# The tail of an expert lookup and the layer norm and projections behind it: fewer ScalarE one-hots, halved scatter, interleaved norm

## What was changed

For the last tile ScalarE makes 9 one-hots and VectorE 23. The norm of the first two quarters is taken up before and behind the scatter of tile 6: centre ahead of it, squares between the parts of the weights, variance and `ln_back` behind it, and ScalarE copies the turned weights of tile 7 ahead of the compacting of tile 6. The scatter of tile 7 comes in two halves of 16 groups with the third quarter's centre between them; its activation and its products with `up` come in two halves as well (`activate_half`, `up_half`), with the third quarter's `ln_back` between the halves of the products. The projections of the first half of the tokens are put between the steps of the norm's last quarter, in other banks of PSUM. The norm's functions take the bank as an argument.

```diff
 ACT_B = 14
+ACT_B_LAST = 9
+HALVES = 2
+ROT_BANKS = ((0, 4, 6, 0), (4, 6, 0, 2))
...
-        def ln_centre(pe, c, x):
-            pe.matmul(B[:, 2 * c, 0:Q], L["centre"][:, :], quarter(x, c), start=True, stop=True) \
+        def ln_centre(pe, c, x, bank=None):
+            pe.matmul(B[:, 2 * c if bank is None else bank, 0:Q], L["centre"][:, :], quarter(x, c), start=True, stop=True) \
               .then_inc(sem("ln_centred"), 1)
 
-        def ln_variance(pe, n, c):
+        def ln_variance(pe, n, c, bank=None):
             pe.wait_ge(sem("ln_squared"), 4 * n + c + 1)
-            spread(pe, "mean", sq, c * Q, SEQ, 2 * c + 1).then_inc(sem("ln_variance"), 1)
-
-        def ln_back(pe, n, c):
+            if bank is not None:
+                pe.wait_ge(sem("ln_out"), 4 * n + c + 1)
+            spread(pe, "mean", sq, c * Q, SEQ, 2 * c + 1 if bank is None else bank).then_inc(sem("ln_variance"), 1)
...
-            def weight_parts(n, b):
+            def first_parts(n, b):
                 act.wait_ge(sem("pk_weights"), n + 1)
                 act.activation(b["x4b"][:, 0, :], b["wn"][:, :, :].rearrange("p h c -> p (h c)"), ACT.Copy) \
                    .then_inc(sem("pk_part0"), 1)
+
+            def second_parts(n, b):
                 act.wait_ge(sem("pk_rem"), n + 1)
                 act.activation(b["x4b"][:, 1, :], b["rem"][:, :, :].rearrange("p h c -> p (h c)"), ACT.Copy) \
                    .then_inc(sem("pk_part1"), 1)
 
-            def b_onehots(i):
+            def weight_parts(n, b):
+                first_parts(n, b)
+                second_parts(n, b)
+
+            def b_onehots(i, act_b=ACT_B):
 
                 n = width(i)
                 at, m = COLS["minus"][0], BLOCKS * QUAD * n
                 act.wait_ge(sem("pk_ab"), i * 3 + 3)
-                for b in range(ACT_B):
+                for b in range(act_b):
                     last = act.activation(far[:, b, 0:m], eb[:, 0:m], ACT.Abs, bias=cols[0:BLOCK, at + b:at + b + 1])
                 last.then_inc(sem("pk_far"), 1)
                 act.wait_ge(sem("pk_far"), i + 1)
-                for b in range(ACT_B):
+                for b in range(act_b):
                     last = act.activation(bt(n)[:, :, :, b, :],
                                           far[:, b, 0:m].rearrange("p (c j g) -> p c j g", c=BLOCKS, j=QUAD),
                                           ACT.Relu, scale=-1.0, bias=1.0)
...
-                weight_parts(nth(i), pk)
+                if more:
+                    weight_parts(nth(i), pk)
...
             act_tile(NT - 1, 2, False)
+            warm(act, ACT.Sqrt, LN_BLOCK)
+            first_parts(nth(NT - 1), pk)
+            ln_square(act, LN_BLOCK, 0, 0)
+            second_parts(nth(NT - 1), pk)
+            ln_square(act, LN_BLOCK, 1, 1)
+            ln_deviation(act, LN_BLOCK, 0, 0)
+            ln_deviation(act, LN_BLOCK, 1, 1)
+            transposed_out(NT - 1)
             compact(NT - 2)
-            transposed_out(NT - 1)
-            b_onehots(NT - 1)
-
-            warm(act, ACT.Sqrt, LN_BLOCK)
-            for c in range(2):
-                ln_square(act, LN_BLOCK, c)
-            for c in range(2):
-                ln_deviation(act, LN_BLOCK, c)
-
-
+            b_onehots(NT - 1, ACT_B_LAST)
             for c in range(2, 4):
-                ln_square(act, LN_BLOCK, c)
-            for c in range(2, 4):
-                ln_deviation(act, LN_BLOCK, c)
+                ln_square(act, LN_BLOCK, c, c)
+                ln_deviation(act, LN_BLOCK, c, c)
...
-            def pk_scatter(i):
+            def pk_scatter(i, first=0, end=None):
 
                 n = width(i)
+                end = n if end is None else end
                 pe.wait_ge(sem("pk_bt"), i + 1)
                 pe.wait_ge(sem("pk_bt_act"), i + 1)
                 pe.wait_ge(sem("pk_aw"), i + 1)
-                for g in range(n):
+                for g in range(first, end):
...
+            def up_half(half):
+
+                g = slice(half * GROUPS // HALVES, (half + 1) * GROUPS // HALVES)
+                out = B[:, 4, 0:QUAD * GROUPS].rearrange("p (j g) -> p j g", j=QUAD)[:, :, g]
+                pe.wait_ge(sem("pk_wg"), NT + half)
+                for a in range(EA):
+                    for q in range(PARTS):
+                        last = pe.matmul(out, L["up"][:, a, :], wg[:, :, g, a, q], start=(a == 0 and q == 0),
+                                         stop=(a == EA - 1 and q == PARTS - 1))
+                last.then_inc(sem("pk_out"), 1)
+
+            def qkv(hf, k):
+
+                for q in range(2):
+                    at = (2 * hf + q) * Q
+                    last = pe.matmul(B[:, ROT_BANKS[hf][k] + q, 0:Q], L["qkv"][:, k, :], x2[:, at:at + Q],
+                                     start=True, stop=True)
+                last.then_inc(sem("rot_linear"), 1)
...
-            pe_tile(NT - 1, 2, False)
+
+            pk_turn(NT - 2)
+            pk_up(NT - 3)
+            pe.wait_ge(sem("pk_s1"), nth(NT - 1) + 1)
+            pe.wait_ge(sem("pk_h"), -(-HALF // TILE) + 1)
+            for c in range(2):
+                ln_centre(pe, c, h, c)
+            pk_scatter(NT - 2)
+            for c in range(2):
+                ln_variance(pe, LN_BLOCK, c, c)
             pk_turn(NT - 1)
-
-            pe.wait_ge(sem("pk_h"), -(-HALF // TILE) + 1)
-            ln_centre(pe, 0, h)
+            for c in range(2):
+                ln_back(pe, LN_BLOCK, c, c)
             pk_up(NT - 2)
+            pk_scatter(NT - 1, 0, GROUPS // 2)
+            pe.wait_ge(sem("pk_h"), NT)
             pe.wait_ge(sem("pk_xt"), NT)
-            ln_centre(pe, 1, h)
-            ln_variance(pe, LN_BLOCK, 0)
-            pk_scatter(NT - 1)
-            pe.wait_ge(sem("pk_h"), NT)
-            ln_variance(pe, LN_BLOCK, 1)
-            for c in range(2):
-                ln_back(pe, LN_BLOCK, c)
-            pk_up(NT - 1, 4)
-
+            ln_centre(pe, 2, h, 2)
+            pk_scatter(NT - 1, GROUPS // 2, GROUPS)
+            ln_variance(pe, LN_BLOCK, 2, 2)
+            up_half(0)
+            ln_back(pe, LN_BLOCK, 2, 2)
+            up_half(1)
 
             pe.wait_ge(sem("pk_h"), NT + 1)
-            for c in range(2, 4):
-                ln_centre(pe, c, h)
-            for c in range(2, 4):
-                ln_variance(pe, LN_BLOCK, c)
-            for c in range(2, 4):
-                ln_back(pe, LN_BLOCK, c)
+            ln_centre(pe, 3, h, 3)
             loaded(pe, "qkv")
             pe.wait_ge(sem("ln_done"), 4 * LN_BLOCK + 2)
-            for hf in range(2):
-                for k in range(4):
-                    if hf:
-                        pe.wait_ge(sem("rot_parts"), k + 1)
-                    elif k == 2:
-                        pe.wait_ge(sem("ln_done"), 4 * LN_BLOCK + 4)
-                    for q in range(2):
-                        at = (2 * hf + q) * Q
-                        last = pe.matmul(B[:, 2 * k + q, 0:Q], L["qkv"][:, k, :], x2[:, at:at + Q],
-                                         start=True, stop=True)
-                    last.then_inc(sem("rot_linear"), 1)
+            qkv(0, 0)
+            ln_variance(pe, LN_BLOCK, 3, 3)
+            qkv(0, 1)
+            qkv(0, 2)
+            ln_back(pe, LN_BLOCK, 3, 3)
+            pe.wait_ge(sem("rot_parts"), 1)
+            qkv(0, 3)
+            pe.wait_ge(sem("ln_done"), 4 * LN_BLOCK + 4)
+            for k in range(4):
+                pe.wait_ge(sem("rot_parts"), min(k + 2, 4))
+                qkv(1, k)
             for g in range(4):
-                pe.wait_ge(sem("rot_parts"), 4 + 2 + g // 2 + 1)
+                pe.wait_ge(sem("rot_parts"), 4 + g // 2 + 1)
...
+            pe.wait_ge(sem("rot_parts"), 8)
             at_scores(0, 0)
...
-            def onehots(i):
+            def onehots(i, act_b=ACT_B):
                 n = width(i)
                 m = BLOCKS * QUAD * n
                 dve.wait_ge(sem("pk_ab"), i * 3 + 3)
-                for b in range(ACT_B, EB):
+                for b in range(act_b, EB):
...
-            def activate_last(j):
-
-                dve.wait_ge(sem("pk_scattered"), NT)
-                r = slice(EB * j, EB * (j + 1))
-                at = EXTRA + (NT - 1) * GROUPS
-                return dve.tensor_tensor(
-                    wg[r, j, 0:GROUPS].rearrange("p (k g) a q -> p k g a q", k=4),
-                    scattered(r, j, GROUPS).rearrange("p k g (a q) -> p k g a q", a=EA),
-                    gelu[r, :, at:at + GROUPS].rearrange("p a (k g) -> p k g a", k=4).unsqueeze(4)
-                    .to_broadcast([EB, 4, GROUPS // 4, EA, PARTS]), ALU.mult)
+            def activate_half(half):
+
+                dve.wait_ge(sem("pk_scattered"), NT + half)
+                at = EXTRA + (NT - 1) * GROUPS + half * GROUPS // HALVES
+                for j in range(QUAD):
+                    r = slice(EB * j, EB * (j + 1))
+                    last = dve.tensor_tensor(
```

(107 more changed lines are left out.)

## The program it belongs to

```python
# the lookup, for each token and each of 8 heads
fs, pos = jax.lax.top_k(cs, K)                     # K = 16 of the candidates
fi = jnp.take_along_axis(ci, pos, axis=-1)
w = jax.nn.softmax(fs, axis=-1)
down = expert_down[fi]
up = expert_up[fi]
inner = jnp.einsum('bsd,bshkd->bshk', hidden_states, down)
act = jax.nn.gelu(inner, approximate=False)
out = jnp.einsum('bshk,bshko->bso', act * w, up)
...
# the tower
h = h + _L0_ffn_ref(_layernorm(h, axis=-1), ...)   # the lookup
h = h + _L1_attn_ref(_layernorm(h, axis=-1), ...)
# inside the attention block
q = (src @ Wq.T).reshape(B, S, H, hd)
k = (src @ Wk.T).reshape(B, S, H, hd)
v = (src @ Wv.T).reshape(B, S, H, hd)
q = _rope(q, cos, sin)
k = _rope(k, cos, sin)
scores = jnp.einsum('bqhd,bkhd->bhqk', q, k) * scale
```

## Baseline

| | us |
|---|---|
| time, median of 3 runs | 611.97 (611.36 to 615.89) |
| the profiled execution's own time | 616.62 |
| its span | 614.8 |
| PE busy | 459.8 (75%) |
| DVE busy | 463.9 (75%) |
| ACT busy | 310.8 (51%) |
| POOL busy | 159.9 (26%) |

### Its profile

How to read it: one execution, slowest core, us unless ns; L and a number is a source line. 1 busy time by engine, 2 the same in 40 slices (tenths; PEclk the granted TensorE clock), 3 DMA queues, 4 the chain that set the end, 5 groups by cost and what they waited for, 6 DMA issues and landing times.

```text
span 614.8 us, 11456 instructions
## 1 busy us (share of the span) xinstructions
PE 459.8 (75%) x3329; PEld 400.4 (65%) x3329; DVE 463.9 (75%) x2293; ACT 310.8 (51%) x744; POOL 159.9 (26%) x158
## 2 busy tenths in 40 slices
PE   4489998992318565574846449999988769999997
PEld 3377786892217454463735448778876569999996
DVE  4962355659999999999999652457649867888886
ACT  3133325755274766657373681045544435656653
POOL 0100000010204121230403120074309424554553
PEclk9887779966556675757565565699979989999999
DMA  8400000000000000000000003000000000000000
GB/s 277 168 1 2 0 1 1 1 2 1 1 1 2 2 1 0 0 0 0 0 0 2 1 0 138 1 1 0 0 1 1 2 0 1 1 0 0 0 2 36
DMA packets 4784, 9.91 MB, mean 16 GB/s; under 512 B 2036, under 2 KB 3060, under 8 KB 4364
## 3 DMA queue, kind: packets, MB, share of 16 engines
q1 hardware_dynamic: 4748, 9.46, 4.4%
HBM read 8.93 MB, written 0.53 MB: 15 GB/s over the span
## 4 chain that ended last, share of the span: by engine, by line
PE 47%; DVE 41%; ACT 6%; issue 4%; DMA 0%; DVEq 0%; POOL 0%; SPq 0%; ACTq 0%
PE PS L1282 16%; PE PS L362 6%; DVE arena L1524 4%; DVE pk_iu L1538 4%; DVE pk_iu L1523 4%; DVE pk_raw L1531 3%; DVE arena L1564 2%; PE PS L1203 2%; DVE pk_raw L1515 2%; PE PS L1082 2%; PE PS L1189 2%; ACT arena L726 2%; PE PS L958 2%; DVE pk_cc L1588 2%; DVE arena L1573 2%
## 5 line engine op out<-in xcount | busy, mean ns | idle before, releaser
L1082 PE MATMUL PS<-arena 128*128 128x48 bf16 x520 | 54.0, 283 | 66.4 <-ACT arena L730 66.4
L1082 PEld LDWEIGHTS PS<-arena 128*128 128x128 bf16 x520 | 52.5, 150 | 69.6 <-issue 69.6
L573 POOL TENSOR_TENSOR mhl<-arena,mhh 128x520 fp32r<-128x520 f32 x32 | 54.3, 1696 | 56.3 <-DVE mhh L338 56.3
L1096 PE MATMUL PS<-wg,in_up 128*128 128x128 f32 (+1 forms) x192 | 46.3, 412 | 9.8 <-POOL wg L499 9.8
L878 ACT ACTIVATE arena<-PS,in_cols 128x260 f32<-128x260 f32 x128 | 51.0, 479 | 4.0 <-PE PS L1282 0.5
L1096 PEld LDWEIGHTS PS<-wg,in_up 128*128 128x128 f32 x192 | 40.8, 246 | 16.0 <-POOL wg L499 13.4
L726 ACT ACTIVATE arena<-eb,in_cols 128x256 bf16<-128x256 bf16 (+1 forms) x112 | 45.9, 497 | 2.4 <-DVE eb L1556 2.4
L362 PE MATMUL PS<-inv,in_back 128*128 128x65 f32 (+1 forms) x288 | 39.9, 298 | 7.1 <-DVE inv L414 3.7
L362 PEld LDWEIGHTS PS<-inv,in_back 128*128 128x128 f32 x288 | 37.2, 210 | 9.6 <-DVE inv L414 4.7
L338 DVE CAST mhh<-arena 128x520 fp32r<-128x520 f32 x64 | 28.2, 445 | 16.8 <-ACT arena L878 15.6
L1282 PE MATMUL PS<-xh,w1h 128*128 (+1 forms) x128 | 40.1, 313 | 0.0
(11 more groups left out here) (269 smaller groups left out, 1276.1 us busy)
## 6 DMA issues: line engine op xcount, KB each, us to landing
in_mw<-in_mw_dram SPq DMA_DIRECT2D x1, 2048.0 KB
arena<-in_mw_dram SPq DMA_DIRECT2D x1, 2048.0 KB, 7.6
arena<-in_pat_dram SPq DMA_DIRECT2D x1, 1024.0 KB, 5.9
out_dram<-h SPq DMA_DIRECT2D x1, 520.0 KB, 2.7
arena<-in_tokw_dram SPq DMA_DIRECT2D x1, 512.0 KB, 3.9
in_w<-in_w_dram SPq DMA_DIRECT2D x2, 256.0 KB, 3.4
in_uvw<-in_uvw_dram SPq DMA_DIRECT2D x1, 320.0 KB
in_qkv<-in_qkv_dram SPq DMA_DIRECT2D x1, 320.0 KB, 3.6
```

The costliest lines, as they stand in the source:

```text
L573: pool.tensor_tensor(mhl[:, e % 2, 2:4, :], mhid[:, e % 2, 2:4, :], mhh[:, e % 2, 2:4, :], ALU.subtract) \
L1082: last = pe.matmul(B[:, 4 + g // (n // 4), at:at + 48], bt(n)[:, k, :, :, g].rearrange("p j b -> p (j b)"), aw(n)[:, :, :, k, :].rearrange ...
L1096: last = pe.matmul(B[:, bank, 0:QUAD * n], L["up"][:, a, :], wg[:, :, 0:n, a, q], start=(a == 0 and q == 0), stop=(a == EA - 1 and q == PA ...
```

## Forecast, written ahead of the run

The prediction took the stretch as bound by a chain crossing all engines; its terms summed to -3.5 us, and about -2 from the clock, so -5.5 us: 606.5 us, range 602.5 to 610.5.

## Timing with the edit

The kernel now needs 0.57% more time.

The changed kernel takes 615.65 us in the median where the kernel before took 612.2 us. The ratio is 1.0057, with a 95% interval of 1.0033 to 1.0081: 0.57% or 3.5 us slower. The profiled execution took 617.34 us and its span is 615.5 us; before it was 616.62 and 614.8 us. Medians are over all executions and ratios over those at most 1.5% above the fastest of their kernel; the traced executions of the kernel before (616.62 us) and of the run with one wait more (618.63 us) lie above that bound, so of these two the text compares pieces, not whole times.

What follows compares the result with a forecast made beforehand.

Steps and rivals of the forecast that it cites:

- the last scatter 3.3 us earlier: Last tile's scatter: ScalarE's one-hots no longer limit it, products with `up` behind GpSimd do; start near 367.4 from 370.69 us.
- 3.5 us more behind it for products in halves: Last scatter to last addition to `h`: halves of `up` cost about 5 us, one `ln_back` less returns 1.7, centre costs 0.3.
- 3.7 us less between the last addition to `h` and the scores: Norm of two quarters alone ahead of projections, 6.2 us, becomes one quarter's among them, 2.5 us: 3.7 us won.
- 2 us from TensorE's higher clock: Projections and second half of `up`: TensorE busy without a break runs more at 2.4 GHz, worth 1 to 3 us.
- its later start, 2.5 us forecast: GpSimd's activation of tile 6 starts some 2.5 us later than 355.11, behind weights' copy and later turn, and takes 4.01 us.
- its strongest way to a slower kernel: VectorE's 23 one-hots and GpSimd slow each other, scatter gains nothing, halved `up` pays 5 us at 1.2 GHz: 613.5 us.

## Looking back

### Why the prediction was wrong

The forecast was 606.5 us, 5.5 us faster. It was a sum of four terms: the last scatter 3.3 us earlier, 3.5 us more behind it for products in halves (its terms as written, 5 less 1.7 and 0.3 more, give 3.6), 3.7 us less between the last addition to `h` and the scores, and 2 us from TensorE's higher clock. Measured were 615.65 us in the median against 612.2, a ratio of 1.0057 (1.0033 to 1.0081). In the traces the stretch that was changed, from the end of the scatter of tile 6 to the first scores, took 53.48 us against 52.96, so it was 0.5 us longer where 5.5 less were forecast. Of these 6.0 us, 3.1 are missing ahead of the last scatter, 0.4 behind it, 0.5 between the addition and the scores, and 2 in the clock.

**The main cause: the gain ahead of the last scatter was lost to a collision of VectorE and GpSimd that the change itself sets up.** The prediction priced GpSimd's activation of tile 6, the last but one, at the 4.01 us that it took before, and it took 7.21; its later start, 2.5 us forecast, came as forecast. In the kernel before, ScalarE copied out (compacted) the scattered weights of tile 6 first, so GpSimd started at 355.11 us and was nearly through when VectorE's 18 one-hots began at 358.35. The change copies the turned weights of the last tile first, which frees VectorE's 23 one-hots at 356.90 us and GpSimd's work only at 357.89. VectorE's run of back-to-back operations then held GpSimd's first operation for 3.56 us, in place of 0.94. The products with `up` wait for GpSimd and stand ahead of the scatter on TensorE, so the scatter came 17.65 us behind the one before it, and 17.81 before the change: of 3.3 us forecast, 0.2 were had. One run moves nothing but the overlap: with one wait added to the changed kernel, which puts VectorE's one-hots behind GpSimd's work, GpSimd took 3.94 us, the distance fell to 14.5 us and the median to 612.39 us. With ScalarE's order put back in its place (tile 6 compacted ahead of the copy), which also lets GpSimd start earlier, it took 4.02 us, the distance fell to 12.9 us and the median to 611.16 us. The prediction named this collision as its strongest way to a slower kernel, at 613.5 us, and left it out of the sum: the rows that it rested on had GpSimd's time only where GpSimd had started first.

The Trainium skill, "SBUF — State Buffer", section "SBUF: two separate sides", says that a VectorE operation in a two-port mode, or one with two inputs in SBUF, takes the pair of ports that VectorE shares with GpSimd as an exclusive lock for the whole instruction, and that whichever comes second is blocked and not just slowed. The trace agrees with the blocking: GpSimd's operation of 0.94 us, which came second, took 3.56 us and ended 0.8 us behind the last of VectorE's back-to-back one-hots. Here it was kept out over a run of operations and not by a single one.

**The products in halves cost about what was forecast, and did not pay.** From the last scatter to the last addition it took 20.15 us against 16.24: 3.9 us more where the prediction had 3.5. A set of 12 products on 64 columns took 5.31 and 5.13 us in the chain, one on 128 columns 5.51 before the change. With one set put back alone that piece took 16.44 us, 3.7 less. The overlap for which the halves were made was not needed: VectorE's second half of the activation was done at 381.36 us, and TensorE came to use it at 385.71. What the first half did fill was the wait for the third quarter's inverse, which with one set stood open for 1.0 us (375.31 to 376.30 us).

The Trainium skill, "TensorE: Matmul & The Clock Gate", section "LDWEIGHTS (loading the stationary operand)", has the time of a weight load go by the columns of the weights. The trace agrees in that the moving side made little difference: 24 loads of 128 columns took 5.20 us beside products on 64 columns and 5.34 beside products on 128, at granted clocks of 0.50 and 0.58.

**The norm's last quarter among the projections saved nearly what was forecast.** From the addition to the scores it took 15.68 us against 18.91, 3.2 us less where the prediction had 3.7, with the projections at the same clock (below).

**The clock gave nothing.** This is the second step that failed. It was that TensorE, busy without a break, would run the second half of `up` and more of the projections at 2.4 GHz, for 1 to 3 us. It was busy without a break from 366 to 391 us, and the granted clock still fell: 1.00 (2.4 GHz) from 371 to 373 us, 0.50 (1.2 GHz) from 375 to 378.5, in the middle of the scatter, and 0.50 through both halves of `up`, from 378.8 to 391 us. Windows of the changed kernel (length, busy us and counts of PE, PEld, DVE, ACT and POOL, then the granted clock):

```profile
393.00:403.20 10.20, 10.20 (x50) 8.07 (x49) 6.12 (x10) 0.39 (x2) 3.77 (x4) 0.79 0.00 0
...
371.00:373.00 2.00, 2.00 (x22) 2.00 (x20) 0.24 (x1) 0.00 (x0) 0.00 (x0) 1.00 0.00 0
375.00:378.50 3.50, 3.50 (x37) 3.35 (x39) 1.75 (x5) 0.40 (x1) 0.00 (x0) 0.50 0.00 0
...
378.80:391.00 12.20, 12.20 (x60) 12.02 (x56) 2.90 (x8) 0.31 (x1) 0.00 (x0) 0.50 0.47 173
```

The projections ran at 0.79, as before (0.80 from 393.4 to 402.3 us). A higher clock was to be had: with only the split of the one-hots, 9 on ScalarE and 23 on VectorE, put into the kernel before, the unchanged projections ran in 7.07 us in place of 8.94, and with the products in one set the changed kernel had 0.99 from 380 to 391 us and went from the addition to the scores in 13.12 us.

**What stays open.** The stretch is 0.5 us longer in the traces, and the median 3.5 us; the cause of the other 3 us is not shown. Behind the first scores the two traces do not differ: they take 208.9 us before and 208.8 us after. Three observations bear on it.

The time goes with the granted clock of the whole execution. Of the changed kernel's 20 executions, the five at 0.785 to 0.793 took 610.84 to 612.86 us and the fifteen at 0.777 to 0.784 took 615.04 to 617.79. The kernel before, in its later executions that took under 616 us, had 0.788 to 0.803. Where in the kernel most executions of the changed one have the lower clock is not shown.

Ahead of the stretch, the traced executions differ with the same code: the scatter of tile 6 ended at 352.95 us in the first trace of the kernel before and at 350.40 in the second, 613.93 us in all. The changed kernel's was traced once, at 353.27.

Behind the first scores, four variants of the changed kernel took longer: 211.5 us with ScalarE's order put back, 215.1 with the products in one set or with the wait added, 213.8 with order and set both put back. With the products in one set the clock was lower between 70 and 110 us behind the first scores: 0.77, 0.55, 0.79 and 0.52 in four windows of 10 us, where the kernel before had 1.00, 1.00, 0.85 and 0.81. That other executions of the changed kernel meet the same would account for the difference, and was not shown. For this reason a gain in the stretch is not a gain in the time of the same size: with ScalarE's order put back the stretch was 5.9 us shorter than in the changed kernel and the median 4.5 us, and with the products in one set 6.3 and 2.6 us.

### What to carry to other kernels

Before moving work on one engine ahead, look which other engines it releases and whether two of them then start together; a VectorE run of short bf16 operations beside a GpSimd operation on the chain cost 3.2 us here, and a wait that left VectorE idle for 5 us won them back. Splitting a set of fp32 products on 128 moving columns into two on 64 nearly doubled its time here (5.31 and 5.13 us against 5.51), since each half loads all the weights again; do it only where the next step waits for the first half. Test a bundle's parts alone: moving 5 of the last tile's one-hots from ScalarE to VectorE, and nothing else, had a ratio of 0.9921, and the whole bundle 1.0057.

### What the hardware showed beyond this

The blocking is not even-handed. Where GpSimd was already at work, in the kernel before, its four operations took 4.01 us, hardly more than the 3.94 that they took with VectorE idle, and one operation of VectorE took 0.85 us in place of 0.23. Where VectorE's run of one-hots came first, in the changed kernel, GpSimd's first operation ended only behind the run, at 3.56 us in place of 0.94, and the one-hots lost nothing: 23 took 3.21 us beside GpSimd and 3.21 alone. Beside VectorE's four multiplications with two inputs both lost: these took 4.83 us in place of 1.97, and GpSimd's operations 1.16 in place of 0.94.

The scatter did not follow the clock. The two halves of the last scatter, 32 products each on 48 bf16 columns, took 3.30 and 3.31 us in the chain of the changed kernel; the first ran at a mean granted clock of 0.87 and the second at 0.50. The fp32 products that spread the norm's inverse back over the features did follow it: 16 of them took 3.61 us at 0.50 in the kernel before, and 2.00 us at 1.00 in that kernel with 9 one-hots on ScalarE and 23 on VectorE. From the chain of waits of the latter:

```profile
382.98 2.00 PE PS L363 x16
```

So the scatters here gained nothing from the higher clock, and fp32 products with new weights each time took little more than half as long.
